# Projections of q, k and V as three fp32r products of split operands, in an attention block with group norm

## The chip, the cores and the metric

The kernel runs on one core of one Trainium2 chip. The metric is the time of one execution on the device, in microseconds, as the median of several runs.

## The reference

Sixteen images of 1024 tokens (32 x 32) and 512 channels go through one attention block with a group norm ahead of it. All data is float32.

```
g   = x.reshape(B, L, 32 groups, 16)            # B = 16, L = 1024, C = 512
g   = (g - mean(g over L and 16)) * rsqrt(var + 1e-5)
xn  = g.reshape(B, L, C) * gamma + beta
qkv = xn @ w_qkv + b_qkv                        # 512 x 1536
q, k, v = split(qkv), in 8 heads of 64; each times 64 ** -0.25
attn = softmax(q @ k.T)                         # 1024 x 1024 for each head
out  = (attn @ v) heads joined @ w_out + b_out + x
```

## The kernel before

Everything is laid out in steps and turns. A pair of heads (64 rows each, together 128 partitions) and one half of its 512 queries make a block. A block has 8 steps, one for each tile of 128 keys. A turn is two steps. An image has 4 pairs, 8 blocks, 64 steps, 32 turns; the whole run has 512 turns and a prologue and a tail. What is done in which turn is written out by hand in `schedule()` (`put(turn, job...)`), and each engine walks through the turns and does its own part of each. All orders between engines are semaphores. `at` is the turn in which the attention of an image starts.

In each turn TensorE does, in this order: the scores of two steps (line 416: for both heads k_hi q_hi, k_lo q_hi and k_hi q_lo in fp32r, each head on 64 rows, accumulated), two units of `tops` (line 437: scores of every fourth query against 512 keys, from which the shift of the softmax is found, 12 steps ahead), the product prob x v of two earlier steps (line 450, fp32, PV_LAG is 2), a denominator in every fourth turn (line 467), side work for the group norm (transposes of a tile of x on line 481, the two group products on lines 484 and 488), and one item (line 519). An item is a product of 128x512 over 4 tiles of channels: one half of q or k of a pair ("qk", 16 per image), a tile of V ("v", 8), a tile of the output projection ("out", 8). So there is just one item in each of the 32 turns of an image, apart from the first and last images. They are all fp32, and all share one PSUM bank (`item`) once the steps have begun, two more before that.

VectorE does in each turn: the maximum over the first `tops` (line 660), the item of the turn before (q_lo or k_lo, line 727, or the residual sum of an out item, line 744), the subtraction of the shift from the scores of one step (line 650), the second maximum, the second subtraction, two maxima of copies (line 667), the combined row `mrow` once in four turns (line 673), and then the other jobs of the turn: statistics (line 683), group norm's small operations (689 to 716), reciprocals. ScalarE: the item of the turn before (k_hi, q_hi or v, lines 598 and 605), two copies of `tops` (564), two exps (558), and the other jobs: copies of transposed x (584), normalize (589), the denominator's copy (611). GpSimd adds up the prob tiles of a block over the keys (783, 786), and then does the jobs of its turn: the power that gives `rstd` (794), the addition of the output bias to a residual tile (800, in the turn of its out item) and the multiplication of an output block by its reciprocals (806). SyncE issues all DMAs but those of the weights, in the order of the turns: x tiles, the row of shifts to DRAM and back as a broadcast, denominators out and back, reciprocals out and back, residual tiles and stores.

SBUF holds the whole `w_qkv` (24 KB of each partition), two images of normalized x (`xn`, 32 KB), two images of V (32 KB), three slots of q and k (hi and lo), four prob tiles, ten output blocks (`o`).

Of the kernel before, what the change touches and what calls it, by code (L numbers as in the profile page):

```python
# [5 lines left out]
F32 = mybir.dt.float32  # L6
# [5 lines left out]
P = 128  # L12
# [25 lines left out]
NSLOT = 3  # L38
NP = 4
NO = 10  # L40
NRES = 4
NXT = 2
QK_ITEMS = [(1, 0), (1, 1), (0, 0), (0, 1)]
# [4 lines left out]
def schedule():  # L48
# [79 lines left out]

def sums_through(s):
# [4 lines left out]
def build(nc, x, gamma, beta, w_qkv, b_qkv, w_out, b_out, out):  # L134
# [3 lines left out]
    with ExitStack() as ctx:  # L138
# [12 lines left out]
        wqkv = sb("wqkv", [P, CT, 3 * C])  # L151
# [11 lines left out]
        xn = sb("xn", [P, 2, CT, L])  # L163
# [17 lines left out]
        v = sb("v", [P, 2, TT, C])  # L181
# [11 lines left out]
        o = sb("o", [P, NO, HALF])  # L193
        res = sb("res", [P, NRES, C])

        shift_dram = nc.dram_tensor("shift_dram", [2, 2, P, CT], F32, kind="Internal").ap()
# [14 lines left out]
        s_wqkv = sem("s_wqkv")  # L211
# [103 lines left out]

        block = ctx.enter_context(nc.Block())

        @block.sync
        def _(sp):
            def do(job):  # L320
                kind = job[0]
                if kind == "x_load":
# [5 lines left out]
                    sp.dma_start(stage, x_rows[b * L + tt * P:b * L + (tt + 1) * P, :]).then_inc(loaded, 16)  # L328
                elif kind == "shift_row":
                    j = job[1]  # L330
                    sp.wait_ge(s_row, j + 1)
                    if j >= 2:
# [68 lines left out]
        def _(pe):  # L401
# [39 lines left out]
            def step_pv(s):  # L441
# [7 lines left out]
                for e in range(2):  # L449
                    mm = pe.matmul(pv[rows(e), :], v[:, b % 2, kt, (2 * pair + e) * D:(2 * pair + e + 1) * D],  # L450
# [40 lines left out]
            def do_item(key):  # L491
# [355 lines left out]
```

## Time and profile before

| | us |
|---|---|
| median of 3 runs | 4347.19 |
| lowest and highest | 4338.05, 4349.9 |
| the profiled execution | 4341.16 |
| its span | 4339.4 |
| busy: TensorE matmul | 4133.1 (95%) |
| busy: weight load (beside matmul) | 1914.3 (44%) |
| busy: VectorE | 2887.7 (67%) |
| busy: ScalarE | 2184.1 (50%) |
| busy: GpSimd | 2453.6 (57%) |

The profile is one execution. An engine's busy time is the time in which at least one of its compute instructions ran; TensorE's matmuls overlap each other at their ends, so that a group's busy time is less than its count times its mean. The idle time before an instruction is put down to the engine whose semaphore came last. DVE is VectorE, ACT ScalarE, POOL GpSimd, SP SyncE, PEld the load of weights into TensorE. The other time of the profiled execution, 1.8 us, lies around the span. The rows that the prediction uses stand in a section of their own below.

### The profile page before, as it was taken

Reading aid. Unit: us, or ns where it says so; the run is one execution under the profiler, and the core shown is the slowest. Engines: PE = TensorE matmul, PEld = TensorE weight load, DVE = VectorE, ACT = ScalarE, POOL = GpSimd, SP = SyncE. Lnnn points to the kernel's source line nnn. Section 1 sums busy time; section 2 is a strip of 40 time slices with the busy share of each in tenths; the row PEclk is TensorE's granted clock in tenths of the full one; section 3 lists DMA queues with packets and bytes.
Section 4 is the critical chain, followed back from the end, with each engine's and each line's share of the span. In section 5 each row is a group of like instructions: output and inputs, shape, how many; then the busy total and the mean of one; then the engine's idle time right before and its main releaser. Section 6 shows DMA issues by size and latency. Waiting matters only on the chain. (4 is left out here: it accounts for less than half of the span.)

```text
span 4339.4 us, 52395 instructions
## 1 busy us (share of the span) xinstructions
PE 4133.1 (95%) x17480; PEld 1914.3 (44%) x17480; DVE 2887.7 (67%) x4039; ACT 2184.1 (50%) x2881; POOL 2453.6 (57%) x1178
## 2 busy tenths in 40 slices
PE   7899999999999999999999999999999999999998
PEld 3444444444444444444444444444444444444443
DVE  3766667666666666766667666676666667666665
ACT  2555554555555454554545545555454554545543
POOL 0655555555555555555555555555555555555556
PEclk9999999999999999999999999999999999999999
DMA  1102112121111201102111020211202112021111
GB/s 66 47 23 71 40 44 60 28 74 33 47 57 33 72 30 54 55 28 76 30 57 50 25 80 29 60 44 39 72 23 64 45 43 64 28 69 37 40 50 62
DMA packets 170597, 211.32 MB, mean 49 GB/s; under 512 B 87008, under 2 KB 87008, under 8 KB 170336
## 3 DMA queue, kind: packets, MB, share of 16 engines
q1 hardware_dynamic: 169184, 203.77, 15.8%
q10 hardware_dynamic: 1152, 4.19, 0.2%
q8 instruction: 148, 2.42, 0.2%
q14 instruction: 113, 0.93, 0.1%
HBM read 172.76 MB, written 35.13 MB: 48 GB/s over the span
## 5 line engine op out<-in xcount | busy, mean ns | idle before, releaser
L786 POOL TENSOR_TENSOR key_sum<-key_sum,prob 128x1024 f32<-128x1024 f32 x768 | 1817.3, 2366 | 1303.7 <-ACT prob L558 1246.8
L660 DVE TENSOR_REDUCE mx<-tops 128x1 f32<-128x512 f32 x1024 | 702.5, 686 | 1129.7 <-PE tops L437 1129.5
L558 ACT ACTIVATE prob<-prob 128x1024 f32<-128x1024 f32 x1024 | 1081.3, 1056 | 622.2 <-DVE prob L650 621.2
L650 DVE TENSOR_TENSOR prob<-scores,shift 128x1024 f32<-128x1024 f32 x1024 | 1243.8, 1215 | 7.8 <-POOL key_sum L786 3.8
L450 PE MATMUL pv<-prob,v 128*64 128x512 f32 x4096 | 998.1, 608 | 1.7 <-ACT prob L558 1.7
L564 ACT ACTIVATE tops<-tops 128x512 f32<-128x512 f32 x1024 | 611.3, 597 | 745.0 <-PE tops L437 735.9
L519 PE MATMUL item<-xn,wqkv 128*128 128x512 f32 x2016 | 928.5, 603 | 1.4 <-ACT v L605 1.4
L667 DVE TENSOR_REDUCE mx<-tops 128x1 f32<-128x512 f32 x1024 | 649.7, 676 | 0.0
L783 POOL TENSOR_TENSOR key_sum<-prob 128x1024 f32<-128x1024 f32 x128 | 302.1, 2360 | 526.0 <-ACT prob L558 526.0
L519 PEld LDWEIGHTS item<-xn,wqkv 128*128 128x128 f32 x2016 | 364.1, 191 | 499.6 <-issue 496.5
L519 PE MATMUL item<-wout,o 128*128 128x512 f32 x1032 | 496.9, 626 | 17.8 <-DVE res L744 7.6
L437 PE MATMUL tops<-k_hi,q_hi 64*128 64x512 f32 x2048 | 433.6, 419 | 61.9 <-DVE mx L660 54.3
L416 PE MATMUL scores<-q_hi,k_hi 64*128 64x512 f32 x2048 | 459.7, 444 | 0.6 <-DVE prob L650 0.5
L519 PE MATMUL item<-wqkv,xn 128*128 128x512 f32 x992 | 458.9, 605 | 0.0
L450 PEld LDWEIGHTS pv<-prob,v 128*64 128x64 f32 x4096 | 249.0, 136 | 420.1 <-issue 415.6
L416 PE MATMUL scores<-q_lo,k_hi 64*128 64x512 f32 x2048 | 406.9, 391 | 0.0
L416 PE MATMUL scores<-q_hi,k_lo 64*128 64x512 f32 x2048 | 404.3, 389 | 0.0
L416 PEld LDWEIGHTS scores<-q_hi,k_hi 64*128 64x128 f32 x2048 | 192.8, 184 | 410.5 <-issue 378.5
L437 PEld LDWEIGHTS tops<-k_hi,q_hi 64*128 64x128 f32 x2048 | 317.3, 306 | 120.6 <-DVE mx L660 75.5
L519 PEld LDWEIGHTS item<-wout,o 128*128 128x128 f32 x1032 | 196.0, 200 | 278.4 <-issue 238.9
L519 PEld LDWEIGHTS item<-wqkv,xn 128*128 128x128 f32 x992 | 178.2, 189 | 276.4 <-issue 276.1
L744 DVE TENSOR_TENSOR res<-item,res 128x512 f32<-128x512 f32 x128 | 88.4, 691 | 199.1 <-POOL res L800 156.8
(60 smaller groups left out, 2083.5 us busy)
## 6 DMA issues: line engine op xcount, KB each, us to landing
shift<-shift_dram SPq DMA_DIRECT2D x128, 512.0 KB, 4.0
res<-in_x SPq DMA_DIRECT2D x134, 256.0 KB, 3.0
rec<-rec_dram SPq DMA_DIRECT2D x256, 128.0 KB, 2.9
out<-res SPq DMA_DIRECT2D x128, 256.0 KB, 2.0
xt<-in_x SPq DMA_DIRECT2D x122, 256.0 KB, 2.7
wqkv<-in_w_qkv ACTq DMA_DIRECT2D x4, 768.0 KB, 8.8
shift_dram<-mrow SPq DMA_DIRECT2D x128, 4.0 KB, 2.1
den_dram<-den SPq DMA_DIRECT2D x128, 4.0 KB
```

Source lines behind the costliest of these rows:

```text
L416: mm = pe.matmul(scores[:, s % 2, e, :], k[rows(e), slot, tile(kt)], q[rows(e), slot, half(i)], start=(n == 0), stop=(n == 2))
L437: mm = pe.matmul(tops[:, e, :], q_hi[rows(e), slot, i * HALF + t:(i + 1) * HALF:CT], k_hi[rows(e), slot, half(kh)], start=True, stop=True)
L450: mm = pe.matmul(pv[rows(e), :], v[:, b % 2, kt, (2 * pair + e) * D:(2 * pair + e + 1) * D], prob[:, s % NP, half(e)], start=(kt == 0), st ...
L519: mm = pe.matmul(bank_of(key), stationary, moving, start=(ct == 0), stop=(ct == CT - 1))
L558: act.activation(prob[:, s % NP, :], prob[:, s % NP, :], ACT.Exp, scale=SCALE).then_inc(s_exp, 1)
L564: act.activation(tops_1[:, n % 2, :], tops[:, 1, :], ACT.Copy).then_inc(s_copy_1, 1)
L650: dve.tensor_tensor(prob[:, s % NP, :], scores[:, s % 2, :, :].rearrange("p e q -> p (e q)"), shift[:, j % 2, :], ALU.subtract).then_inc(s ...
L660: dve.tensor_reduce(mx[:, j % 2, 0, t, kh:kh + 1], tops[:, 0, :], AX_X, ALU.max).then_inc(s_top_0, 1)
L667: dve.tensor_reduce(mx[:, j % 2, 1, t, kh:kh + 1], tops_1[:, n % 2, :], AX_X, ALU.max).then_inc(s_top_1, 1)
L744: dve.tensor_tensor(res[:, n % NRES, :], bank_of(job), res[:, n % NRES, :], ALU.add).then_inc(s_out, 1)
L783: pool.tensor_tensor(total, prob[:, (s - 1) % NP, :], prob[:, s % NP, :], ALU.add).then_inc(s_sum, 1)
L786: pool.tensor_tensor(total, total, prob[:, s % NP, :], ALU.add).then_inc(s_sum, 1)
```

## The change

Each projection of q, k and V is now three fp32r products instead of one fp32 product: x_hi w_hi, x_lo w_hi and x_hi w_lo, all accumulated in one PSUM bank, 12 matmuls instead of 4. x_hi is the normalized x rounded to fp32r (ScalarE, job "x_hi"), x_lo the rest (VectorE, job "x_lo"); the weights are split likewise once at the start (jobs "w_hi" and "w_lo"). Scores, `tops`, prob x v and the output projection are as before.

The split q and k weights are written to DRAM at the start ("w_store", 8 tiles of 512 KB), and each pair of heads loads its two again ("w_load", three slots); V's stay in SBUF. The normalized x is now one image instead of two, in a plain buffer `x_t` and two split ones. q and k have two slots instead of three, and their copies wait for the number of scores of the pair two back that read the half in question. V is a ring of 12 tiles instead of 16. Output blocks have 5 and 6 places for the two query halves. The raw weights at the start lie in the memory of `o` and `shift`, the split ones for the store in that of `v` and `key_sum`.

The order within an image is new (QK_TURNS, V_TURNS, OUT_TURNS): still one item in a turn, but all jobs that read normalized x lie closer together, and the out items lie in turns 7 to 20 instead of 2 to 13. The bias addition on GpSimd is a job of its own ("res_bias"), two turns ahead of its out item, and the residual's load three turns ahead instead of one. Statistics, group products, `scale` and normalize lie two turns or one earlier; `scale` now has a turn of its own after `group_var`.

```diff
-NSLOT = 3
+NSLOT = 2
 NP = 4
-NO = 10
+NV = 12
+NO = (5, 6)
+NW = 3
 NRES = 4
 NXT = 2
-QK_ITEMS = [(1, 0), (1, 1), (0, 0), (0, 1)]
+
+
+QK_ITEMS = [(0, 0), (1, 0), (1, 1), (0, 1)]
+QK_TURNS = [(-11, -10, -8, -7), (-3, -2, 0, 4), (5, 6, 8, 12), (13, 14, 16, 17)]
+V_TURNS = (-9, -6, -5, -4, -1, 1, 2, 3)
+OUT_TURNS = (7, 9, 10, 11, 15, 18, 19, 20)
...
-            put(at - 30 + tt if b else -30, "x_load", b, tt)
-            put(at - 28 + tt, "x", b, tt)
-            put(at - 14 + tt + 4 * (tt // 4) if b else tt - 7, "v", b, tt)
-            w = at + IMAGE_TURNS + 2 + tt + 4 * (tt // 4)
+            put(at - 32 + tt if b else -32, "x_load", b, tt)
+            put(at - 30 + tt, "x", b, tt)
+            put(at + V_TURNS[tt] if b or tt else V_TURNS[1], "v", b, tt)
+            w = at + IMAGE_TURNS + OUT_TURNS[tt]
             if b == BATCH - 1:
                 w = at + IMAGE_TURNS + tt
-            put(w - 1, "residual", b, tt)
+            put(w - 3, "residual", b, tt)
+            put(w - 2, "res_bias", b, tt)
             put(w, "out", b, tt)
             put(w + 1, "store", b, tt)
         for ct in range(CT):
-            put(at - 24 + ct // 2, "statistics", b, ct, 0)
-            put(at - 20 + ct // 2, "statistics", b, ct, 1)
-            put(at - 16 + ct // 2, "normalize", b, ct)
-        put(at - 18, "group_mean", b)
-        put(at - 17, "group_var", b)
-        put(at - 17, "scale", b)
+            put(at - 26 + ct // 2, "statistics", b, ct, 0)
+            put(at - 22 + ct // 2, "statistics", b, ct, 1)
+            put(at - 17 + ct // 2, "normalize", b, ct)
+            put(at - 14 + ct // 2, "x_hi", b, ct)
+            put(at - 13 + ct // 2, "x_lo", b, ct)
+        put(at - 20, "group_mean", b)
+        put(at - 19, "group_var", b)
+        put(at - 18, "scale", b)
+    for e in range(2 * NPAIR):
+        put(-22, "w_hi", e)
+        put(-18, "w_lo", e)
+        put(-17, "w_store", e)
     for pair in range(PAIRS):
+        at, turns = IMAGE_TURNS * (pair // NPAIR), QK_TURNS[pair % NPAIR]
+        put(at + turns[0] - 3, "w_load", 2 * pair)
+        put(at + turns[1] - 1, "w_load", 2 * pair + 1)
         for n, (which, i) in enumerate(QK_ITEMS):
-            put(8 * pair - 10 + n, "qk", pair, which, i)
-    put(-11, "bias")
+            put(at + turns[n], "qk", pair, which, i)
+    put(-12, "bias")
...
+def o_slot(j):
+
+    return j // NHALF % NO[0] if j % NHALF == 0 else NO[0] + j // NHALF % NO[1]
...
-        wqkv = sb("wqkv", [P, CT, 3 * C])
+
+        wqk = sb("wqk", [P, NW, 2, CT, P], F32R)
+        wv = sb("wv", [P, 2, CT, C], F32R)
...
+                elif kind == "w_store":
+                    e = job[1]
+                    sp.wait_ge(s_w_lo, e + 1)
+                    sp.dma_start(w_dram[e].rearrange("p (a c) -> p a c", a=2), w_parts(e)[2]
+                                 ).then_inc(s_w_first if e < 2 else s_w_store, 16)
+                elif kind == "w_load":
+                    n = job[1]
+                    if n < 2:
+                        sp.wait_ge(s_w_first, 32)
+                    elif n == 2:
+                        sp.wait_ge(s_w_store, 16 * (2 * NPAIR - 2))
+                    if n >= NW:
+                        old = n - NW
+                        sp.wait_ge(s_item, ITEM_NO[("qk", old // 2, old % 2, 1)] + 1)
+                    sp.dma_start(wqk[:, n % NW, :, :, :].rearrange("p a t c -> p (a t c)").bitcast(F32), w_dram[n % (2 * NPAIR)]
+                                 ).then_inc(s_w_load[n % NW], 16)
...
-                    if key == ("qk", 0, *QK_ITEMS[0]):
-                        pe.wait_ge(s_wqkv, 16 * CT)
+                    if kind == "qk":
+                        n = 2 * key[1] + key[2]
+                        pe.wait_ge(s_w_load[n % NW], 16 * (n // NW + 1))
+                    elif b == 0:
+                        pe.wait_ge(s_w_lo, 2 * NPAIR + 1)
                 for ct in range(CT):
                     if kind == "qk":
                         _, pair, which, i = key
-                        at = which * C + (pair % NPAIR) * P
-                        stationary, moving = wqkv[:, ct, at:at + P], xn[:, pair // NPAIR % 2, ct, half(i)]
+                        slot = (2 * pair + which) % NW
+                        terms = [(wqk[:, slot, 0, ct, :], xn_hi[:, ct, half(i)]),
+                                 (wqk[:, slot, 0, ct, :], xn_lo[:, ct, half(i)]),
+                                 (wqk[:, slot, 1, ct, :], xn_hi[:, ct, half(i)])]
                     elif kind == "v":
-                        _, b, tt = key
-                        stationary, moving = xn[:, b % 2, ct, tile(tt)], wqkv[:, ct, 2 * C:3 * C]
+                        tt = key[2]
+                        terms = [(xn_hi[:, ct, tile(tt)], wv[:, 0, ct, :]),
+                                 (xn_hi[:, ct, tile(tt)], wv[:, 1, ct, :]),
+                                 (xn_lo[:, ct, tile(tt)], wv[:, 0, ct, :])]
                     elif kind == "bias":
-                        stationary, moving = o[:, NO - 1, tile(ct)], wout[:, ct, :]
+                        terms = [(bv_row[:, tile(ct)], wout[:, ct, :])]
                     else:
                         _, b, tt = key
                         j = 8 * b + NHALF * ct + tt // CT
-                        stationary, moving = o[:, j % NO, tile(tt % CT)], wout[:, ct, :]
-                    mm = pe.matmul(bank_of(key), stationary, moving, start=(ct == 0), stop=(ct == CT - 1))
+                        terms = [(o[:, o_slot(j), tile(tt % CT)], wout[:, ct, :])]
+                    for n, (stationary, moving) in enumerate(terms):
+                        mm = pe.matmul(bank_of(key), stationary, moving, start=(ct == 0 and n == 0),
+                                       stop=(ct == CT - 1 and n == len(terms) - 1))
...
-                if j >= NO:
-                    old = j - NO
-                    b, i = old // 8, old % NHALF
-                    act.wait_ge(s_item, items_through([("out", b, tt) for tt in range(CT * i, CT * i + CT)]))
-                if j == NO - 1:
+                i = j % NHALF
+                old = j - NHALF * NO[i]
+                if old >= 0:
+                    act.wait_ge(s_item, items_through([("out", old // 8, tt) for tt in range(CT * i, CT * i + CT)]))
+                elif j == 0:
+                    act.wait_ge(s_w_lo, 2 * NPAIR + 1)
                     act.wait_ge(s_item, ITEM_NO[("bias",)] + 1)
-                act.activation(o[:, j % NO, :], pv[:, :], ACT.Copy).then_inc(s_o, 1)
+                act.activation(o[:, o_slot(j), :], pv[:, :], ACT.Copy).then_inc(s_o, 1)
...
-                    if tt == 0 and b >= 2:
-                        act.wait_ge(s_item, items_through([("v", b - 2, n) for n in range(TT)] +
-                                                          [("qk", NPAIR * (b - 1) - 1, *key) for key in QK_ITEMS]))
-                    act.activation(xn[:, b % 2, :, tile(tt)], side_bank(job).rearrange("p (t c) -> p t c", t=CT), ACT.Copy
+                    if tt == 0 and b >= 1:
+                        act.wait_ge(s_xn, CT * b)
+                    act.activation(x_t[:, :, tile(tt)], side_bank(job).rearrange("p (t c) -> p t c", t=CT), ACT.Copy
                                    ).then_inc(s_side_taken, 1)
+                elif kind == "w_hi":
+                    e = job[1]
+                    act.wait_ge(s_wqk_raw, 16 * CT)
+                    act.activation(w_parts(e)[0].bitcast(F32R), w_raw(e), ACT.Copy).then_inc(s_w_hi, 1)
+                    if e == 1:
+                        act.wait_ge(s_wv_raw, 16 * CT)
+                        act.activation(wv[:, 0, :, :], wv_raw, ACT.Copy).then_inc(s_w_hi, 1)
                 elif kind == "normalize":
                     _, b, ct = job
                     act.wait_ge(s_stat, NSTAT * (b + 1))
-                    act.activation(xn[:, b % 2, ct, :], xn[:, b % 2, ct, :], ACT.Identity, bias=off[:, ct:ct + 1],
-                                   scale=mul[:, ct:ct + 1]).then_inc(s_xn, 1)
+                    act.activation(x_t[:, ct, :], x_t[:, ct, :], ACT.Identity, bias=off[:, ct:ct + 1],
+                                   scale=mul[:, ct:ct + 1]).then_inc(s_norm, 1)
+                elif kind == "x_hi":
+                    _, b, ct = job
+                    act.wait_ge(s_norm, CT * b + ct + 1)
+                    if ct == 0 and b >= 1:
+                        act.wait_ge(s_item, items_through([("v", b - 1, n) for n in range(TT)] +
+                                                          [("qk", NPAIR * b - 1, *key) for key in QK_ITEMS]))
+                    act.activation(xn_hi[:, ct, :], x_t[:, ct, :], ACT.Copy).then_inc(s_xn_hi, 1)
...
-                        act.wait_ge(s_scores, 16 * (pair - NSLOT + 1))
+                        act.wait_ge(s_scores, 16 * (pair - NSLOT) + (8, 12, 16, 16)[QK_ITEMS.index((which, i))])
...
-                    if b >= 2:
-                        act.wait_ge(s_pv, PER_IMAGE * (b - 1))
-                    act.activation(v[:, b % 2, tt, :], bank_of(job), ACT.Copy).then_inc(s_v, 1)
+                    n = TT * b + tt
+                    if n >= NV:
+                        old, kt = divmod(n - NV, TT)
+                        act.wait_ge(s_pv, PER_IMAGE * old + PER_IMAGE - TT + kt + 1)
+                    elif n == 0:
+                        act.wait_ge(s_w_first, 32)
+                        act.wait_ge(s_w_store, 16 * (2 * NPAIR - 2))
+                    act.activation(v[:, n % NV, :], bank_of(job), ACT.Copy).then_inc(s_v, 1)
...
+                elif kind == "w_lo":
+                    e = job[1]
+                    hi, lo, _ = w_parts(e)
+                    dve.wait_ge(s_w_hi, e + 1 + (e >= 2))
+                    dve.tensor_tensor(lo.bitcast(F32R), w_raw(e), hi, ALU.subtract).then_inc(s_w_lo, 1)
+                    if e == 2 * NPAIR - 1:
+                        dve.tensor_tensor(wv[:, 1, :, :], wv_raw, wv[:, 0, :, :].bitcast(F32), ALU.subtract
+                                          ).then_inc(s_w_lo, 1)
+                elif kind == "x_lo":
+                    _, b, ct = job
+                    dve.wait_ge(s_xn_hi, CT * b + ct + 1)
+                    dve.tensor_tensor(xn_lo[:, ct, :], x_t[:, ct, :], xn_hi[:, ct, :].bitcast(F32), ALU.subtract
+                                      ).then_inc(s_xn, 1)
...
@@ gpsimd
-                elif kind == "out":
+                elif kind == "res_bias":
```

## Rows read from the trace of the kernel before

**Rows 1.** The page's part 2, the granted clock in 40 slices, in tenths.
```profile
PEclk9999999999999999999999999999999999999999
```

**Rows 2.** Windows view, one steady image: each engine's busy us (instructions), clock, DMA share, GB/s.
```profile
2266.70:2532.90 266.20, 256.30 (x1096) 119.18 (x1092) 180.34 (x253) 136.44 (x180) 153.22 (x73) 0.99 0.16 49
```

**Rows 3.** Timeline: start us, length us, engine, line, operation, output<-input, count, [idle before <-releaser].
```profile
2210.09 0.50 PE L416 MATMUL scores<-q_hi,k_hi 64*128 64x512 f32 x2
...
2210.43 0.39 PE L437 MATMUL tops<-k_hi,q_hi 64*128 64x512 f32 x2
...
2210.87 0.69 DVE L660 TENSOR_REDUCE mx<-tops 128x1 f32<-128x512 f32 x1 [2.17 <-PE tops L437]
...
2211.82 0.42 PE L437 MATMUL tops<-k_hi,q_hi 64*128 64x512 f32 x2
...
2214.03 3.70 PE L519 MATMUL item<-xn,wqkv 128*128 128x512 f32 x8
...
2214.99 1.27 DVE L667 TENSOR_REDUCE mx<-tops 128x1 f32<-128x512 f32 x2
...
2217.66 0.50 PE L416 MATMUL scores<-q_hi,k_hi 64*128 64x512 f32 x2
```

**Rows 4.** Timeline, three later turn starts: after a denominator, around a transposed tile.
```profile
2226.21 0.50 PE L416 MATMUL scores<-q_hi,k_hi 64*128 64x512 f32 x2
...
2271.33 0.51 PE L416 MATMUL scores<-q_hi,k_hi 64*128 64x512 f32 x2
...
2279.30 0.51 PE L416 MATMUL scores<-q_hi,k_hi 64*128 64x512 f32 x2
```

**Rows 5.** Timeline of an out turn that starts at 2241.37.
```profile
2246.08 0.69 DVE L744 TENSOR_TENSOR res<-item,res 128x512 f32<-128x512 f32 x1 [3.25 <-POOL res L800]
...
2248.56 1.07 PE L481 MATMUL tops<-ident,xt 128*128 128x128 f32 x4 [3.18 <-DVE mx L660]
```

**Rows 6.** Windows view of that turn, columns as in rows 2.
```profile
2241.40:2254.30 12.90, 9.72 (x39) 4.76 (x38) 5.64 (x8) 4.40 (x7) 9.16 (x6) 0.87 0.17 61
```

**Rows 7.** Timeline of the turn that starts at 2347.84.
```profile
2350.37 1.22 DVE L712 TENSOR_TENSOR mul<-rstd,gamma_c 128x4 f32<-128x4 f32 x1 [4.08 <-POOL rstd L794]
...
2352.64 0.62 PE L437 MATMUL tops<-k_hi,q_hi 64*128 64x512 f32 x2 [2.90 <-DVE mx L660]
```

**Rows 8.** Groups by line, shapes apart: xcount | busy us, mean ns | idle before, releasers.
```profile
L650 DVE TENSOR_TENSOR prob<-scores,shift 128x1024 f32<-128x1024 f32 x1024 | 1243.8, 1215 | 7.8 <-POOL key_sum L786 3.8 <-POOL key_sum L783 2.4 <-PE pv L450 1.7
...
L519 PE MATMUL item<-xn,wqkv 128*128 128x512 f32 x2016 | 928.5, 603 | 1.4 <-ACT v L605 1.4
...
L416 PE MATMUL scores<-q_hi,k_lo 64*128 64x512 f32 x2048 | 404.3, 389 | 0.0
...
L519 PEld LDWEIGHTS item<-xn,wqkv 128*128 128x128 f32 x2016 | 364.1, 191 | 499.6 <-issue 496.5 <-ACT v L605 3.1
...
L673 DVE TENSOR_TENSOR mrow<-mx 128x8 f32<-128x8 f32 x128 | 72.2, 564 | 11.6
```

**Rows 9.** Timeline, one projection and a weight load inside it.
```profile
2001.57 3.60 PE L519 MATMUL item<-xn,wqkv 128*128 128x512 f32 x8
...
2002.43 0.19 PEld L519 LDWEIGHTS item<-xn,wqkv 128*128 128x128 f32 x1 [0.24 <-issue]
```

**Rows 10.** Timeline, the second pair of normalizes on ScalarE.
```profile
2364.68 2.36 ACT L589 ACTIVATE xn<-xn,off,mul 128x1024 f32<-128x1024 f32 x2
```

**Rows 11.** Timeline, `mrow` beside GpSimd's sums, and the first `mrow` at the start.
```profile
73.53 0.17 DVE L673 TENSOR_TENSOR mrow<-mx 128x8 f32<-128x8 f32 x1
...
2363.12 4.87 POOL L786 TENSOR_TENSOR key_sum<-key_sum,prob 128x1024 f32<-128x1024 f32 x2 [3.47 <-ACT prob L558]
...
2364.96 0.56 DVE L673 TENSOR_TENSOR mrow<-mx 128x8 f32<-128x8 f32 x1
```

**Rows 12.** The page's part 6: KB each, median us from issue to landing.
```profile
shift<-shift_dram SPq DMA_DIRECT2D x128, 512.0 KB, 4.0
```

**Rows 13.** Timeline, the first projections at the start.
```profile
35.40 4.88 PE L519 MATMUL scores<-xn,wqkv 128*128 128x512 f32 x11
```

More of the change, by code:

```diff
@@ L162, in build @@
         xt = sb("xt", [P, NXT, C])
-        xn = sb("xn", [P, 2, CT, L])
+        x_t = sb("x_t", [P, CT, L])
+        xn_hi = sb("xn_hi", [P, CT, L], F32R)
+        xn_lo = sb("xn_lo", [P, CT, L], F32R)
         bn = sb("bn", [P, CT, NHALF, 6])
@@ L180, in build @@
         k_lo = sb("k_lo", [P, NSLOT, L], F32R)
-        v = sb("v", [P, 2, TT, C])
+        v = sb("v", [P, NV, C])
         tops_1 = sb("tops_1", [P, 2, HALF])
@@ L192, in build @@
         rec = sb("rec", [P, HALF])
-        o = sb("o", [P, NO, HALF])
+        o = sb("o", [P, sum(NO), HALF])
         res = sb("res", [P, NRES, C])
+        w_dram = nc.dram_tensor("w_dram", [2 * NPAIR, P, 2 * CT * P], F32, kind="Internal").ap()
         shift_dram = nc.dram_tensor("shift_dram", [2, 2, P, CT], F32, kind="Internal").ap()
@@ L210, in build @@
         s_x_first = sems("s_x_first", TT)
-        s_wqkv = sem("s_wqkv")
+        s_wqk_raw = sem("s_wqk_raw")
+        s_wv_raw = sem("s_wv_raw")
+        s_w_hi = sem("s_w_hi")
+        s_w_lo = sem("s_w_lo")
+        s_w_first = sem("s_w_first")
+        s_w_store = sem("s_w_store")
+        s_w_load = sems("s_w_load", NW)
+        s_norm = sem("s_norm")
+        s_xn_hi = sem("s_xn_hi")
         s_wout = sem("s_wout")
@@ L314, in build, with w_raw, w_parts @@
         DENS_BEFORE = {u: dens_before(u) for u in range(FIRST_TURN, LAST_TURN + 1)}
+        wqk_raw = o[:, 0:2 * CT, :].rearrange("p (t h) c -> p t (h c)", h=2)
+        wv_raw = shift[:, :, :].rearrange("p a (t c) -> p (a t) c", c=C)
+        bv_row = o[:, sum(NO) - 1, :]
+        def w_raw(e):
+            at = e % 2 * C + e // 2 * P
+            return wqk_raw[:, :, at:at + P]
+        def w_parts(e):
+            two = v[:, 2 * e:2 * e + 2, :] if e < NV // 2 else key_sum[:, e - NV // 2, :].rearrange("p (a c) -> p a c", a=2)
+            return two[:, 0, :].rearrange("p (t c) -> p t c", c=P), two[:, 1, :].rearrange("p (t c) -> p t c", c=P), two
         block = ctx.enter_context(nc.Block())
@@ L331, in do @@
                     sp.wait_ge(s_row, j + 1)
+                    if j == 0:
+                        sp.wait_ge(s_w_lo, 2 * NPAIR + 1)
                     if j >= 2:
@@ L449, in step_pv @@
                 for e in range(2):
-                    mm = pe.matmul(pv[rows(e), :], v[:, b % 2, kt, (2 * pair + e) * D:(2 * pair + e + 1) * D],
+                    mm = pe.matmul(pv[rows(e), :], v[:, (TT * b + kt) % NV, (2 * pair + e) * D:(2 * pair + e + 1) * D],
                                    prob[:, s % NP, half(e)], start=(kt == 0), stop=(kt == TT - 1))
@@ L613, in _ @@
             for ct in range(CT):
-                act.dma_start(wqkv[:, ct, :], w_qkv[tile(ct), :]).then_inc(s_wqkv, 16)
+                act.dma_start(wqk_raw[:, ct, :], w_qkv[tile(ct), 0:2 * C]).then_inc(s_wqk_raw, 16)
+            for ct in range(CT):
+                act.dma_start(wv_raw[:, ct, :], w_qkv[tile(ct), 2 * C:3 * C]).then_inc(s_wv_raw, 16)
             for ct in range(CT):
@@ L708, in do @@
                     if b >= 1:
-                        dve.wait_ge(s_xn, CT * b)
+                        dve.wait_ge(s_norm, CT * b)
                     else:
@@ L719, in do @@
                         for ct in range(CT):
-                            dve.tensor_scalar(o[:, NO - 1, tile(ct)], o[:, NO - 1, tile(ct)], bv[:, ct:ct + 1], None,
+                            dve.tensor_scalar(bv_row[:, tile(ct)], bv_row[:, tile(ct)], bv[:, ct:ct + 1], None,
                                               ALU.mult).then_inc(s_bv, 1)
+                elif kind == "w_lo":
[11 more added lines that the diff above has]
+                                      ).then_inc(s_xn, 1)
                 elif kind == "qk":
@@ L747, in _ @@
             dve.memset(ones[:, :], 1.0).then_inc(s_const, 1)
-            dve.memset(o[:, NO - 1, :], 1.0).then_inc(s_bv, 1)
+            dve.memset(bv_row, 1.0).then_inc(s_bv, 1)
             for u in range(FIRST_TURN, LAST_TURN + 1):
@@ L782, in step_sum @@
                         pool.wait_ge(s_den, j - 1)
+                    elif j == 0:
+                        pool.wait_ge(s_w_store, 16 * (2 * NPAIR - 2))
                     pool.tensor_tensor(total, prob[:, (s - 1) % NP, :], prob[:, s % NP, :], ALU.add).then_inc(s_sum, 1)
```

4 lines of the change are left out of this document (2 added, 2 removed).

## The prediction

> **What bounds the kernel now.** I read the page's clock line first, then one image as a stretch, then turns one by one in the timeline. The clock line stays at 9 throughout [rows 1], and one image in steady state takes 266.2 us, 256.3 of them with TensorE busy; VectorE is at 180.3, ScalarE 136.4, GpSimd 153.2 [rows 2]. So the turn is TensorE's, with cover on the others, but the cover has to be checked turn by turn.
>
> An ordinary turn starts at 2210.09 and the next at 2217.66: 7.57 us, of which the projection takes the last 3.63 (from 2214.03) [rows 3]. VectorE's first maximum starts 0.78 us into it and its last one ends at 2216.26, 6.17 in; the next turn needs it again 0.78 after its start, so VectorE has 2.2 us to spare, and up to 0.25 more before TensorE misses its second `tops` pair. A denominator makes a turn 8.55 (+0.98), a transposed tile 7.97 (+0.40) [rows 4]. In one image: 32 x 7.57 = 242.2, 8 x 0.98, 8 x 0.40 and 0.4 for the two group products give 253.7. The missing 12.5 are stalls. Two I can show. In the turn from 2241.37 to 2254.27 VectorE waits 3.25 us for GpSimd's bias add to the residual, TensorE then waits 3.18 for the maximum behind it, and the granted clock drops (0.87 over that turn; transposes take 1.07 instead of 0.66) [rows 5, 6]: 12.90 - 7.97 = 4.93. At 2350.37 VectorE has waited 4.08 for `rstd` and TensorE 2.90 [rows 7]: turn 10.85 instead of 7.57, 3.28. Normalize's turns have 0.45, and what is left, some 3.8, lies in the other out turns, behind the same wait for GpSimd.
>
> **Part 1: three fp32r products in place of an fp32 one.** An fp32 matmul of 512 columns stands in the trace as two records; eight of them make a projection. A run of eight lasts 3.60 [rows 9] and one record 0.60 [rows 8], so starts lie (3.60 - 0.60) / 7 = 0.428 apart; the length of a record fits two passes over 512 columns of 0.214 and a tail of 0.17, and a projection is 16 passes in 3.42 us. fp32r has one pass: its record is 0.39 long in `scores` [rows 8], one such pass and the same tail. A term of two 64-row matmuls takes 0.23 there (from 2210.43 to 2211.82 are six [rows 3]). A 128-row fp32r matmul isn't in the trace. Bounds: 0.214 (a pass of the fp32 item, same rows and columns) and 0.23 (the scores term, with a weight load per row group). I take 0.214, since the row with the same shape has it and a scores term issues twice the instructions. 12 x 0.214 = 2.57, saving 0.855 per projection; the other end saves 0.66. There are 24 x 16 = 384 of them: -328 us (-253).
>
> **Part 2: stalls that go.** The bias add is now two turns ahead of its out item and the residual's load three, so GpSimd has done it (its worst turn, two sums of 2.37, a divide and a bias add of 1.28 each, is 7.3 us and ends in the turn after) before VectorE asks. `scale` is a turn behind `group_var`: GpSimd's power is done by then. What is late next is the ordinary chain. 12.5 less normalize's 0.45: -12.05 per image, for 15 images -181. If only the two shown went, -123.
>
> **Part 3: the splits of x.** ScalarE gets four `x_hi` of 128x1024, two in a turn, like normalize, whose pair takes 2.36 [rows 10]. They start when the last exp is done, 6.1 into a turn, and end at 8.4. Behind an out turn (7.57, out stays fp32) only the copy of `tops` is queued, and it is early enough: nothing. After the second pair of normalizes, in a 6.7 us turn, the copy of the projection (0.69) stands ahead of the `tops` copy: it ends 3.0 in where 1.72 would do: 1.3 per image. The x_hi lie in out turns: nothing.
>
> VectorE gets four `x_lo`, subtractions of 128x1024, both inputs in SBUF, about 1.22 each (the subtraction of that size [rows 8]); alone they'd end at 8.6 in a 7.57 turn, inside the spare time. But look at `mrow`, VectorE's other operation with two SBUF inputs: 0.17 while GpSimd is idle, 0.56 when it starts at 2364.96 inside GpSimd's sum, and it ends at 2365.52 when the first of the two sums ends (2363.12 + 2.4) [rows 11]; the `mul` of 128x4 took 1.22 likewise [rows 7]. It is so in 126 of 128 blocks by the timeline, and the mean of all is 0.56 [rows 8]. So each x_lo can wait up to one sum of 2.37. Turn -13: ready at 6.1, starts 6.75, ends 7.9; then either the second follows at once (9.1, a stall of 0.5) or a sum goes between (11.4, a stall of 2.8). Turn -12: VectorE is free at 7.3, the only sum has just begun and ends at 9.5, two x_lo then end at 11.9, 3.8 into the next turn, where tops should be reduced at 0.8: 2.8. Together 3.3 to 5.6; I take 4.5. Without such waits it is 0. `dev` in the turn after statistics now meets the one sum of a turn that begins at 6.1: 0.6. New waits: 1.3 + 4.5 + 0.6 = 6.4 per image, for 15: +96. The page SBUF — State Buffer of the Trainium skill, section Who interferes with whom, says that a VectorE instruction with two SBUF inputs and a GpSimd one that reads SBUF shut each other out for a whole instruction. The trace agrees as far as mrow goes; by the rule the sum stands, without it 3866 would be the time.
>
> **Part 4: slots, ring, weights, SP.** With two slots the q and k copies wait for 8, 12, 16 and 16 scores of the pair two back; those end at turns 8p-12 to 8p-9, the copies are at 8p-10 or later. Tops of the pair begin at 8p-6, all they need is copied by 8p-7. V tiles 4 to 7 go over tiles whose last pv is in turns -3 to -2, and are copied from turn 0; the last is copied at the start of turn 4, TensorE needs it 2.1 later. All free. A weight load is 512 KB; the shift load of that size lands in 4.0 us, and the engines of DMA are busy 0.16 of an image [rows 2, 12]. It is issued a turn or more ahead. Two of eight per image make SP wait for the item of the turn before, with shift_row and denominator_out behind them; these wait for the end of the same turn anyway. If it came late, a projection would wait at most 4 us, 8 times per image; I take 0.
>
> **Part 5: start.** The first projection is at 35.40, after statistics, group products and normalize [rows 13]. Splitting weights on VectorE (8 x 0.69 and one of 2.3) runs beside normalize, then x_lo: first projection some 7 later. The ring's first copy waits for the stores of 4 MB, by 50 us or so; bounds 0 to +20. +7.
>
> Sum against the profiled run's own time, 4341 (span 4339.4 and 2 around it): 4341 - 328 - 181 + 96 + 7 = 3935. The median shown is 6 above that run: **3941**.
>
> **Rivals.** (a) A pass takes 0.23: +75, 4016. For it: the only fp32r rows have it. (b) The clock falls at the new stalls: 2.8 us of TensorE idle is close to the 3.18 that brought it down and to the 2.90 that didn't [rows 5, 7]. A fall costs 4.93 - 3.18 = 1.8; two per image and the upper 5.6 for x_lo: +4.7 x 15 = 70, 4011. (c) x_lo and dev don't wait, mrow's pattern being one of phase: -5 x 15 = -75, 3866. (d) Slower: every fp32r pass waits for its own weight load. A load of 128x128 lasts 0.191 and a pass 0.214 [rows 8], so 12 x 0.405 = 4.86 against 3.42: +553 in place of -328, 4822. It decides from a pass spacing of 0.302, where +0.203 x 384 = 78 eats the rest of the gain. Against it: in the fp32 item a load of 0.19 starts at 2002.43, amid eight matmuls on the same rows that leave no gap [rows 9], and scores loads once per pass. The page TensorE: Matmul & The Clock Gate of the Trainium skill says (The mechanism) that loads overlap matmuls in flight only where the row group differs, which would be this rival; the same page allows the background weights, and here the trace has the overlap with the same rows. (e) The residual or weight DMAs come late and stalls of some 7 us per image stay: +100, 4040.
>
> **Chances.** Forecast 0.48, (a) 0.17, (b) 0.15, (c) 0.12, (d) 0.04, (e) 0.03, and 0.01 that nothing moves. (a) and (b) together give 4086, (c) with the stalls all gone 3865. Range 3860 to 4050; the likeliest case alone is 3905 to 3980. Runs of this kernel spread by 0.3%, so within that is no change: faster 0.95, same 0.01, slower 0.04.
>
> **What would show it.** fp32r projection matmuls with starts 0.21 apart and a projection turn of 6.7 us: part 1. No wait of `res` for GpSimd, no `mul` wait: part 2. x_lo records longer than 1.22, or a gap ahead of them that ends with a sum, and turns -12 and -11 of some 10 us: part 3. An image of 240 us. I am wrong if starts are 0.3 apart, if VectorE rather than TensorE closes ordinary turns, or if a projection waits for its weights.

## The result and the profile after

The changed kernel takes 4028.01 us (median of 4, 4027.64 to 4028.46), the one before 4342.8 (median of 4): ratio 0.9274, 95% interval 0.9258 to 0.929. The forecast was 3941, the range 3860 to 4050. An image in steady state went from 266.2 us to 245.6 (246.0 in every second one). The page's busy line and the windows view of one image, which answers to [rows 2]:

```profile
PE 3885.2 (97%) x19016; PEld 2191.7 (54%) x19016; DVE 3063.1 (76%) x4112; ACT 2253.7 (56%) x2954; POOL 2513.9 (62%) x1178
```

```profile
2161.10:2406.70 245.60, 240.94 (x1191) 136.22 (x1190) 190.51 (x257) 140.47 (x184) 157.64 (x73) 0.99 0.22 70
```

An ordinary turn with a projection, TensorE alone, from the timeline. It answers to [rows 3]: its start and the next turn's are 6.92 apart, not 7.57, and all of that is the projection's.

```profile
2221.04 0.51 PE L482 MATMUL scores<-q_hi,k_hi 64*128 64x512 f32 x2
...
2224.98 0.50 PE L593 MATMUL item<-xn_hi,wqk 128*128 128x512 f32 x1
2225.31 0.39 PE L593 MATMUL item<-xn_lo,wqk 128*128 128x512 f32 x1
2225.54 0.62 PE L593 MATMUL item<-xn_hi,wqk 128*128 128x512 f32 x2
2226.00 0.39 PE L593 MATMUL item<-xn_lo,wqk 128*128 128x512 f32 x1
...
2227.96 0.51 PE L482 MATMUL scores<-q_hi,k_hi 64*128 64x512 f32 x2
```

From 2225.31 to 2226.00 are three matmuls: 0.23 each, as a term of `scores`, and not the 0.214 of an fp32 pass. The first of a projection has 0.33 ahead of the second.

The longest turn of an image is now turn -12 (2201.27 to 2213.20, 11.93 us where 7.57 would do), here from the timeline with VectorE, GpSimd and what TensorE waits for. (Turns are counted from the start of the image's attention, so turn -12 belongs to the next image.)

```profile
2198.07 5.69 POOL L897 TENSOR_TENSOR key_sum<-key_sum,prob 128x1024 f32<-128x1024 f32 x2 [1.35 <-ACT prob L633]
...
2199.73 5.11 DVE L829 TENSOR_TENSOR xn_lo<-x_t,xn_hi 128x1024 fp32r<-128x1024 f32 x2
...
2203.72 2.25 POOL L917 TENSOR_TENSOR o<-o,rec 128x512 f32<-128x512 f32 x1
2204.77 0.68 DVE L756 TENSOR_REDUCE mx<-tops 128x1 f32<-128x512 f32 x1
...
2205.50 0.62 PE L503 MATMUL tops<-k_hi,q_hi 64*128 64x512 f32 x2 [2.35 <-DVE mx L756]
...
2206.05 3.58 PE L516 MATMUL pv<-prob,v 128*64 128x512 f32 x8
...
2210.01 2.35 DVE L829 TENSOR_TENSOR xn_lo<-x_t,xn_hi 128x1024 fp32r<-128x1024 f32 x2
...
2211.29 3.29 POOL L894 TENSOR_TENSOR key_sum<-prob 128x1024 f32<-128x1024 f32 x1 [5.32 <-ACT prob L633]
```

The first two subtractions take 5.11 us together, the last two 2.35, or 1.18 each (a record is 1.21 long, the next begins a little before it ends). In the first case a sum of GpSimd was running at 2199.73 and another went between the two subtractions; in the second VectorE was first, GpSimd's sum came while the second subtraction ran, and lasted 3.29 instead of 2.4. TensorE stood still 2.35 us, and then the clock fell, as the pv that takes 3.58 instead of 1.94 shows, and the windows view of this turn:

```profile
2201.30:2213.20 11.90, 9.55 (x34) 3.70 (x33) 11.06 (x11) 4.11 (x6) 6.58 (x3) 0.86 0.06 22
```

A second long turn comes from `off`, an operation of 128x4 that the prediction had put at nothing (timeline; columns as above):

```profile
2158.64 4.94 POOL L897 TENSOR_TENSOR key_sum<-key_sum,prob 128x1024 f32<-128x1024 f32 x2 [0.96 <-ACT prob L633]
...
2160.30 0.77 DVE L808 TENSOR_TENSOR mul<-rstd,gamma_c 128x4 f32<-128x4 f32 x1
2161.11 0.16 DVE L810 TENSOR_TENSOR moff<-grp,mul 128x4 f32<-128x4 f32 x1
...
2161.30 2.30 DVE L812 TENSOR_TENSOR off<-beta_c,moff 128x4 f32<-128x4 f32 x1
...
2164.32 0.62 PE L503 MATMUL tops<-k_hi,q_hi 64*128 64x512 f32 x2 [1.31 <-DVE mx L756]
```

`mul` gets in when the first sum ends, `moff` slips through behind it, and `off` waits for the whole second sum: that turn is 9.24 long instead of 7.57.

The stalls of [rows 5, 6] are gone: the waits of `res` for GpSimd (156.8 us in all before) are no longer among the waits, and of `mul`'s wait for `rstd` [rows 7] only one of 1.1 us is left in the whole run, 62.3 before.

### The profile page after: what moved, and what is told of

Read it like the earlier page. It is cut to its first block and busy times, and to the rows that moved or that the text cites. A ratio compares the mean times of both kernels' runs of the same rounds, so it can differ in the third digit from the quotient of the medians.

```text
span 4025.7 us, 55780 instructions
## 1 busy us (share of the span) xinstructions
PE 3885.2 (97%) x19016; PEld 2191.7 (54%) x19016; DVE 3063.1 (76%) x4112; ACT 2253.7 (56%) x2954; POOL 2513.9 (62%) x1178
## 5 line engine op out<-in xcount | busy, mean ns | idle before, releaser
L897 POOL TENSOR_TENSOR key_sum<-key_sum,prob 128x1024 f32<-128x1024 f32 x768 | 1849.7, 2408 | 1020.0 <-ACT prob L633 962.5
L516 PE MATMUL pv<-prob,v 128*64 128x512 f32 x4096 | 1019.1, 619 | 1.3 <-ACT prob L633 1.3
L593 PE MATMUL item<-xn_hi,wqk 128*128 128x512 f32 x2016 | 697.4, 407 | 0.0
L894 POOL TENSOR_TENSOR key_sum<-prob 128x1024 f32<-128x1024 f32 x128 | 314.3, 2455 | 432.2 <-ACT prob L633 432.2
L593 PE MATMUL item<-wout,o 128*128 128x512 f32 x1032 | 480.5, 609 | 18.8 <-POOL o L917 12.1
L593 PEld LDWEIGHTS item<-xn_hi,wqk 128*128 128x128 f32 x2016 | 379.2, 188 | 207.3 <-issue 130.3
L593 PE MATMUL item<-xn_lo,wqk 128*128 128x512 f32 x1008 | 396.5, 393 | 0.0
L593 PE MATMUL item<-wv,xn_hi 128*128 128x512 f32 x1000 | 324.8, 406 | 0.0
L593 PEld LDWEIGHTS item<-wv,xn_hi 128*128 128x128 f32 x1000 | 178.7, 188 | 109.0 <-issue 75.7
```

Of the source, the lines that this page charges most:

```text
L516: mm = pe.matmul(pv[rows(e), :], v[:, (TT * b + kt) % NV, (2 * pair + e) * D:(2 * pair + e + 1) * D], prob[:, s % NP, half(e)], start=(kt ...
L593: mm = pe.matmul(bank_of(key), stationary, moving, start=(ct == 0 and n == 0), stop=(ct == CT - 1 and n == len(terms) - 1))
L894: pool.tensor_tensor(total, prob[:, (s - 1) % NP, :], prob[:, s % NP, :], ALU.add).then_inc(s_sum, 1)
L897: pool.tensor_tensor(total, total, prob[:, s % NP, :], ALU.add).then_inc(s_sum, 1)
```

## The experiments

The code cuts are shortened to the lines that matter; `...` stands for what is left out. Each ratio is against executions of the kernel before that were timed beside the run (medians 4337.8 to 4341.8).

**How much do the products bring, how much the rest?** The three products become one again, of the hi parts alone; the run leaves out the two terms with lo parts, but still makes the splits.

```diff
-                        terms = [(wqk[:, slot, 0, ct, :], xn_hi[:, ct, half(i)]),
-                                 (wqk[:, slot, 0, ct, :], xn_lo[:, ct, half(i)]),
-                                 (wqk[:, slot, 1, ct, :], xn_hi[:, ct, half(i)])]
+                        terms = [(wqk[:, slot, 0, ct, :].bitcast(F32), xn_hi[:, ct, half(i)].bitcast(F32))]
...
```

> The changed kernel, but each projection of q, k and V is again one fp32 product (of the hi parts alone, the two terms with lo parts are left out); all moved jobs, splits, slots and weight loads stay. Theory: the three fp32r products save 0.65 us per projection, as the ordinary turns of 6.92 against 7.57 say, and the rest of the gain is the stalls that went. Then this runs in 4028 + 384 x 0.65 = 4278, less some 15 because longer turns cover the remaining waits better: 4263. Rival: the whole gain is the fp32r products, and the moved jobs brought nothing: 4343. Rival: the moved jobs brought more than the products: under 4200.

Measured: 4252.16 (4249.93 to 4256.39), ratio to before 0.9799 (0.9782 to 0.9815). So the products bring 224 of the 315 us and the rest 91 (86 against the kernel before beside it); 4263 were expected, so the products bring a little less and the rest a little more. The ordinary turn is 7.57 as foretold. The 0.58 per projection instead of 0.65 is cover, more of it than the 15 us I had allowed: with longer turns the wait for `off` makes its turn 0.98 longer instead of 1.67, `dev`'s costs nothing instead of 0.7, and the turn behind the second normalizes has 0.26 instead of 0.93.

**Does VectorE wait for GpSimd, or is it just full?** From the second image on, subtractions with two SBUF inputs become statistics with one; the run leaves out the low part of x there.

```diff
-dve.tensor_tensor(xn_lo[:, ct, :], x_t[:, ct, :], xn_hi[:, ct, :].bitcast(F32), ALU.subtract)
+dve.bn_stats(spare[:, ct, 0, :], xn_hi[:, ct, half(0)].bitcast(F32))
+dve.bn_stats(spare[:, ct, 1, :], xn_hi[:, ct, half(1)].bitcast(F32))
```

> The changed kernel, but from the second image on each subtraction that makes x_lo (two SBUF inputs, 1.18 us alone) is replaced by two batch-norm statistics over the same 1024 elements (one SBUF input, 1.27 us together), so that VectorE has as much to do but never reads a second SBUF operand there; the low part of x of the later images is left out. Theory: the long turn (11.9 against 7.57 us once per image) comes from VectorE and GpSimd shutting each other out. Then it falls to 7.6 and the run to 4028 - 15 x 4.3 = 3963. Rival: it is VectorE's own load in these turns: no change, 4020 to 4035.

Measured: 3965.98 (3963.52 to 3967.0), ratio 0.914 (0.9127 to 0.9154). The two turns are 7.61 and 7.88, and the clock doesn't fall any more between 270 and 3900 us. The timeline shows four statistics beside both sums of GpSimd, which take their usual 2.4 each:

```profile
2165.61 4.91 POOL L902 TENSOR_TENSOR key_sum<-key_sum,prob 128x1024 f32<-128x1024 f32 x2 [1.37 <-ACT prob L634]
...
2167.27 0.68 DVE L834 BATCH_NORM_STATS2 spare<-xn_hi 128x6 f32<-128x512 f32 x1
2167.87 0.68 DVE L835 BATCH_NORM_STATS2 spare<-xn_hi 128x6 f32<-128x512 f32 x1
2168.46 0.68 DVE L834 BATCH_NORM_STATS2 spare<-xn_hi 128x6 f32<-128x512 f32 x1
2169.06 0.68 DVE L835 BATCH_NORM_STATS2 spare<-xn_hi 128x6 f32<-128x512 f32 x1
```

So VectorE isn't full there: with as much to do it has the time, and 62 us of the run come from how the subtractions and GpSimd's operations meet. The statistics differ from the subtractions in their output too, 6 elements instead of 1024. That this isn't the cause is seen on the subtraction of the shift, which also writes 128x1024 to SBUF but has one of its inputs in PSUM. None of the 1024 in the changed kernel's trace takes more than 1.23, with GpSimd at work or idle (1.21 in the mean). So, of the two, it is the second SBUF operand. Here is one beside a GpSimd operation, from the timeline of the last run below:

```profile
1914.18 2.38 POOL L906 TENSOR_TENSOR xn_lo<-x_t,xn_hi 128x1024 fp32r<-128x1024 f32 x1
1914.33 1.21 DVE L746 TENSOR_TENSOR prob<-scores,shift 128x1024 f32<-128x1024 f32 x1
```

**Why 0.23 for an fp32r matmul?** Two runs, on the weights and on the columns. The first leaves out half of each result from the second image on, the second changes all q, k and V projections.

```diff
-mm = pe.matmul(bank_of(key), stationary, moving, ...)
+mm = pe.matmul(bank_of(key)[0:64, :], stationary[:, 0:64], moving, ...)
```

> The changed kernel, but from the second image on the projections' stationary operands have 64 columns instead of 128 (half of each result is left out); the moving operand, the number of matmuls and of weight loads stay. Theory: an fp32r matmul starts 0.23 us after the one before because the load of its 128 columns of weights takes that long and can't start earlier; with 64 columns the load is shorter and the spacing falls to the 0.214 of a pass: 360 x 12 x 0.016 = 70 us less, 3958. Rival: a fixed cost for each fp32r matmul, or a lower rate per streamed column: the spacing stays 0.23, 4028.

```diff
-mm = pe.matmul(bank_of(key), stationary, moving, ...)
+for part in (slice(0, 256), slice(256, 512)):
+    mm = pe.matmul(bank_of(key)[:, part], stationary, moving[:, part], ...)
```

> The changed kernel, but each matmul of a q, k or V projection is split into two of 256 columns, each with its own weight load (24 matmuls per projection). Theory (the weight load sets the spacing of 0.23): each half still takes 0.23, a projection 5.5 us instead of 2.8, 384 x 2.76 = 1060 more, 5090. Rival, a fixed cost of 0.017 for each matmul beside 256 columns at 2.4 GHz: 24 x 0.124 = 2.97, some 4105. Rival, fp32r streams a column in 0.45 ns instead of 0.417: no change, 4028.

Measured: 4011.84 with 64 columns of weights (2 runs, ratio 0.9247, 0.9228 to 0.9265), 4052.87 with matmuls of 256 (2 runs, ratio 0.9341, 0.9323 to 0.936). A weight load of 64 columns lasts 0.135 instead of 0.188, and the spacing is still 0.23; the 16 us less are mainly in the gap behind the first matmul of a projection (0.28 in the median instead of 0.33), in turns of 6.86:

```profile
2103.22 0.40 PE L594 MATMUL item<-xn_lo,wqk 128*64 128x512 f32 x1
2103.45 0.62 PE L594 MATMUL item<-xn_hi,wqk 128*64 128x512 f32 x2
2103.91 0.40 PE L594 MATMUL item<-xn_lo,wqk 128*64 128x512 f32 x1
```

With 256 columns each pair takes 0.235 to 0.24, some 0.118 for one, though every one has its own load of 0.188 (a row of that kernel's groups by line, then the timeline, where two loads take 0.31 together):

```profile
L595 PEld LDWEIGHTS item<-xn_lo,wqk 128*128 128x128 f32 x2016 | 309.2, 188 | 0.0
```

```profile
2101.00 0.31 PEld L595 LDWEIGHTS item<-xn_lo,wqk 128*128 128x128 f32 x2
...
2101.11 0.40 PE L595 MATMUL item<-xn_lo,wqk 128*128 128x256 f32 x2
2101.35 0.63 PE L595 MATMUL item<-xn_hi,wqk 128*128 128x256 f32 x4
2101.82 0.40 PE L595 MATMUL item<-xn_lo,wqk 128*128 128x256 f32 x2
```

My theory, that the weight load sets the spacing, falls in both runs, by 1040 us in the second. The rival that nearly holds is the rate: an fp32r column takes 0.45 ns (0.46 in matmuls of 256) where a column of an fp32 pass takes 0.418. The 25 us for twice the instructions are 0.065 per projection, 5 ns for each matmul added. A cost of 17 ns for each matmul, which would explain 0.23 without a lower rate, would have given 4105. Why the rate is lower stays open.

**One part of the change alone: the bias addition.** In the kernel before:

```diff
-            put(w - 1, "residual", b, tt)
+            put(w - 3, "residual", b, tt)
+            put(w - 2, "res_bias", b, tt)
```

> The kernel before with one part of the change alone: the residual's load three turns and the bias addition on GpSimd two turns ahead of the out item; everything else as before. Theory: this takes away the wait of VectorE for GpSimd in the out turns and with it the fall of the clock once per image: 4.9 us in one turn and some 3.8 in the others, 15 times, 131 in all: 4210. Rival: only the turn with the long wait matters, the others are hidden: 15 x 4.9 = 74, 4267. Rival: GpSimd's work merely moves and delays its sums: no change, 4340.

Measured: 4210.43 (4209.65 to 4213.15), ratio 0.9701 (0.9686 to 0.9715). The number is the theory's, in part by luck. By turns, the out turns have no excess left (turns 2 to 13 are 7.57, with a tile 7.96, with a denominator too up to 8.94). The wait for `rstd`, 4.07 on VectorE and 2.90 on TensorE as in [rows 7], now brings the clock down in some images and not in others: that turn lasts 10.84 in six of 15 images, 12.49 in eight and 13.51 in one. Here is TensorE behind the wait, in the one of 13.51 and in the next image, whose turn lasts 10.84:

```profile
2279.94 0.81 PE L438 MATMUL tops<-k_hi,q_hi 64*128 64x512 f32 x2 [2.90 <-DVE mx L661]
...
2539.61 0.62 PE L438 MATMUL tops<-k_hi,q_hi 64*128 64x512 f32 x2 [2.90 <-DVE mx L661]
```

An image without the fall takes 257.0, 9.2 less than before and not the 8.7 of the theory. Where the clock falls, 1.65 or more are given back, so that a steady image is 258.2 us in the mean, 8.0 less; the first images, with longer turns before, gained more.

**The move of scale, undone.**

```diff
-        put(at - 18, "scale", b)
+        put(at - 19, "scale", b)
```

> The changed kernel with one move undone: scale in the turn of group_var again, as in the kernel before. Theory: VectorE then waits for GpSimd's power, which comes behind two sums and a bias addition, until 3.6 us into the next turn, TensorE loses 2.9 there (3.3 in the kernel before), and the 1.7 of off's wait goes with it: 15 x 1.5 = 22 more, 4050. Rival: the wait for off stays as well: 15 x 3 = 45 more, 4073. Rival: nothing gained by that move: 4028.

Measured: 4078.35 (4072.83 to 4078.43), ratio 0.9392 (0.9378 to 0.9406): near the rival of 4073, not my theory of 4050. But the rival's mechanism isn't there either: it wanted `off`'s wait to stay, and the turn that `off` had lengthened is back at 7.57, since the late small operations now come while GpSimd does nothing. VectorE waits 4.68 for `rstd`, and the turn is 11.72 instead of 6.92:

```profile
2179.18 0.16 DVE L808 TENSOR_TENSOR mul<-rstd,gamma_c 128x4 f32<-128x4 f32 x1 [4.68 <-POOL rstd L905]
...
2180.40 0.70 PE L503 MATMUL tops<-k_hi,q_hi 64*128 64x512 f32 x2 [2.79 <-DVE mx L756]
...
2181.03 3.50 PE L516 MATMUL pv<-prob,v 128*64 128x512 f32 x8
```

So 4.8 less 1.7, 15 times, is 47, and 50 were measured. My theory had the wait right (TensorE stands still for 2.79), but not that the clock falls behind it: the pv of that turn takes 3.50 instead of 1.94, the granted clock of the turn is 0.85.

**The small operations on GpSimd.** dev, dev2, mul, moff and off are issued by GpSimd instead of VectorE in the same turns.

```diff
-dve.tensor_tensor(off[:, :], beta_c[:, :], moff[:, :], ALU.subtract).then_inc(s_stat, 1)
+pool.tensor_tensor(off[:, :], beta_c[:, :], moff[:, :], ALU.subtract).then_inc(s_stat, 1)
```

> The changed kernel with the small operations of the group norm that have two SBUF inputs (dev, its square, mul, moff, off, all 128x4) moved from VectorE to GpSimd, behind its sums in the same turns. Theory: on VectorE dev waits 2.0 us and off 2.2 us for a whole sum of GpSimd and make the turns behind them 0.7 and 1.7 longer; on GpSimd they wait for nobody: 15 x 2.4 = 36 less, 3992. Rival: behind two sums they end too late, ScalarE's normalize waits and the turns stay long: 4028 or more.

Measured: 3995.73 (3994.8 to 3997.87), ratio 0.9206 (0.9192 to 0.922). The turn of 9.24 is 7.58, the one of 8.84 is 8.13. The theory holds; it had said 3992.

**The subtractions among GpSimd's sums.** A first order of them, on top of the run before. "x_lo_pool" is a subtraction issued by GpSimd, "x_lo_early" one on VectorE ahead of its last two maxima of the turn:

```diff
-            put(at - 13 + ct // 2, "x_lo", b, ct)
+            put(at - 13 + (ct >= 2), ("x_lo", "x_lo_pool", "x_lo_early", "x_lo_early")[ct], b, ct)
```

> As the run with the small operations on GpSimd, and the four subtractions for x_lo spread: the first on VectorE at the end of turn -13, the second on GpSimd in that turn, the last two on VectorE in turn -12 ahead of its last two maxima, before GpSimd's only sum of that turn begins. Theory: no subtraction waits for a whole sum with TensorE behind it; the turn of 11.9 us falls to some 7.8: 3992 - 15 x 4.1 = 3931. Rival: the one on GpSimd or the early ones hold up the exp or the sums, and half of it comes back: 3960.

Measured: 3999.66 (3998.59 to 4001.52), ratio 0.9213 (0.9198 to 0.9229): no gain, worse than both expectations. The timeline says why:

```profile
2187.79 2.37 POOL L906 TENSOR_TENSOR xn_lo<-x_t,xn_hi 128x1024 fp32r<-128x1024 f32 x1
2190.12 1.27 POOL L932 TENSOR_TENSOR o<-o,rec 128x512 f32<-128x512 f32 x1
2190.17 5.63 DVE L816 TENSOR_TENSOR xn_lo<-x_t,xn_hi 128x1024 fp32r<-128x1024 f32 x2
2191.42 3.30 POOL L884 TENSOR_TENSOR key_sum<-prob 128x1024 f32<-128x1024 f32 x1
...
2197.64 0.82 PE L503 MATMUL tops<-k_hi,q_hi 64*128 64x512 f32 x2 [2.87 <-DVE mx L756]
```

The subtraction on GpSimd pushed the divide to just before VectorE's pair; the pair waited for the divide, let the sum in between, and took 5.63. The next order, without the first one, puts GpSimd's subtraction behind the sum:

```diff
+            put(at - 13 + (ct >= 1), ("x_lo", "x_lo_early", "x_lo_early", "x_lo_pool")[ct], b, ct)
```

> As the run with the small operations on GpSimd, and the subtractions for x_lo placed by GpSimd's sums: the first on VectorE at the end of turn -13, the second and third on VectorE in turn -12 ahead of its last two maxima, with nothing of GpSimd between (the one on GpSimd in the run before had brought the divide into just that place), the fourth on GpSimd behind its only sum of turn -12. Theory: only a sum or divide of GpSimd that is running when VectorE comes makes it wait; here each comes at a gap, and the turn of 11.9 falls to 7.6: 3996 - 15 x 4.3 = 3931. Rival: the divide of turn -13, late by the first subtraction, runs into the second: a whole sum's wait again, 3980 to 4000. Rival: the fourth comes too late for the first projection of turn -11: 3945.

Measured: 3929.42 (3927.45 to 3929.68), ratio 0.9051 (0.9036 to 0.9066), as the theory had it (3931). The turns -12 and -11 are 7.57 and 7.84. The last step spreads normalize:

```diff
-            put(at - 17 + ct // 2, "normalize", b, ct)
+            put(at - 17 + (0, 0, 1, 2)[ct], "normalize", b, ct)
```

> As the run before, with the last two normalizes in two turns instead of one. Theory: the copy of a projection and of tops behind two normalizes costs 0.9 us per image in the next turn; behind one it costs nothing: 13 less than the run before, 3918. Rival: the normalize moved into a turn with a denominator costs as much there: 3931.

Measured: 3917.24 (3916.37 to 3918.53), ratio 0.9025 (0.9011 to 0.9038), 2.7% under the changed kernel and the fastest here. The theory had said 3918. In its timeline the pair on VectorE comes 1.1 after the divide is done and takes 2.35; the sum waits for it (3.35), the fourth subtraction ends before the next sum:

```profile
1907.23 1.28 POOL L932 TENSOR_TENSOR o<-o,rec 128x512 f32<-128x512 f32 x1
1909.62 2.35 DVE L816 TENSOR_TENSOR xn_lo<-x_t,xn_hi 128x1024 fp32r<-128x1024 f32 x2
1910.87 3.35 POOL L884 TENSOR_TENSOR key_sum<-prob 128x1024 f32<-128x1024 f32 x1 [2.36 <-ACT prob L633]
...
1914.18 2.38 POOL L906 TENSOR_TENSOR xn_lo<-x_t,xn_hi 128x1024 fp32r<-128x1024 f32 x1
```

One image of this kernel in the windows view: TensorE has no idle time left.

```profile
1867.25:2105.11 237.86, 237.86 (x1189) 135.89 (x1188) 181.69 (x250) 140.47 (x184) 159.79 (x79) 1.00 0.23 72
```

## Why the prediction came out 87 us low

The direction and the mechanisms held; one term, the pass, was mis-sized by 79 us, and one wait, `off`'s, was priced at nothing and cost 25. That is more than the 87; smaller terms went the other way.

- **Part 1, the pass.** I took 0.214 and bounded it by 0.23, from the scores term. It is 0.23: 0.65 per projection, not 0.855, 384 x 0.205 = 79 us. That is rival (a), whose 4016 is 12 from the result. My reason for setting the scores row aside, that it issues twice the instructions, was wrong: with twice the instructions the two 256-wide halves still took 0.235 to 0.24. The row with the same data type was the nearer one, not the row with the same shape.
- **Part 2, the stalls that go.** They went. For the bias alone, the first of these steps, 131 were measured where some 131 were expected; scale's move brings 50. That the two add up to the 181 of the prediction is partly luck: with the bias alone the clock fell in nine images behind the wait for `rstd`, and with scale's move undone there is a fall that isn't in the 3.28 of [rows 7], less the 1.7 of `off`. What the prediction left out is that scale's own operations, once away from the wait for `rstd`, meet GpSimd's sums. I had applied the waits of two-input operations to `dev` and x_lo and not to mul, moff and off. That is 1.7 per image, 25 us.
- **Part 3, the splits.** x_lo: 4.5 expected per image, 4.35 measured, 62 us by the run that takes the second operand away (65 by turns). The sum was right, the parts weren't: turn -13's pair was let down by a sum between the two, as the upper bound had it, with VectorE free 3.5 us into the next turn (3.8 foretold). Turn -12's pair, for which I had foretold 2.8, cost nothing, because the stall before had brought VectorE ahead of the sum; and the clock fell at the first (rival (b)), for 2.0. That these make up the 4.5 is luck. (My 2.8 was a slip as well: an end at 11.9 in a turn of 7.57 is 4.3 into the next, which is a stall of 3.3.) `dev`: 0.6 foretold, 0.7 found. Normalize: 1.3 foretold, 0.9 found.
- **Part 4, slots, ring and weights.** No wait of a projection for its weights or for a slot in steady state; a weight load lands in 4.5 us. As foretold.
- **Part 5, the start.** The first projection is at 45.84 us, 35.40 before: 10.4 later, not 7. Its low parts are done at 42.1; what it waits for last, 9.18 us of TensorE's time, is its weights, back from DRAM. The first scores are at 91.1 all the same, 94.1 before, because 11 projections stand ahead of them instead of 13, and shorter ones.
- **Rivals.** (c), that VectorE doesn't wait, is refuted by the run with statistics. (d), the exposed weight load, is refuted by the spacing and by both runs on it: loads of 0.188 overlap each other and go with matmuls 0.118 apart. (e) did not occur.

By image: 240.0 foretold (266.2 less 20.5 and 12.05, and 6.4 more), 245.8 found (mean of 245.6 and 246.0). The passes are 24 x 0.205 = 4.9 of it and `off` 1.7. That is 0.8 too much: 0.4 of it is normalize, the rest I have not taken apart.

## What to carry to other kernels

Keep as bounds for the rate of an operation that the trace doesn't show both the row with the same data type and the one with the same shape; here the first was the right one. List every VectorE operation with two SBUF operands, however small, and lay it beside GpSimd's timeline: each can cost a whole GpSimd operation (`off`, of 128x4, took 2.30 us), and two in a row let one in between. Where TensorE is the bound and the others are at 56 to 76%, as here, the order in which jobs fall can decide more than their sum: three moves without a change of the arithmetic brought 111 us here.

## What the runs showed that I had not expected

- An fp32r matmul streams a column in 0.45 ns with weights of 64 or of 128 columns, and in 0.46 when it is 256 wide instead of 512, against 0.418 in an fp32 pass.
- Matmuls 0.118 us apart, each with a weight load of 0.188: loads overlap each other (two in 0.31), and the length of a load's record is no bound on the spacing.
- With the bias alone, the granted clock fell in nine of 15 images and not in the other six behind the same idle stretch of TensorE of 2.90 us. In other runs it fell behind ones of 2.35 and 2.79.
- Of two subtractions on VectorE in a row, a GpSimd sum went between when it came while the first ran (5.11 and 5.63 for the two); when it came only after the second had begun, it had to wait for that one, and the two took 2.35.
